# A second MoE whose rows are turned by VectorE's 32x32 blocks, not by TensorE

## The chip, the cores and the metric

The kernel runs on one core of one Trainium2 chip. The metric is the device time of one execution in microseconds (us); the time of a kernel is the median of its runs.

## What is computed

The input x has 8 batches of 1024 rows of 256 numbers, in fp32. The reference applies two layers. The first is a state-space scan and a routed MoE with a shared expert; the second an attention whose softmax runs over its single head, and the MoE that this change touches:

```
x  = x + _L0_attn_ref(xn) + _L0_ffn_ref(xn)
xn = _layernorm(x)
x  = x + _L1_attn_ref(xn) + _L1_ffn_ref(xn)

# _L1_ffn_ref: E = 8 experts, K = 2 per row, capacity = 2 * 8192 / 8 = 2048 rows an expert
scores = softmax(xt @ wg); topv, topi = top_k(scores, 2); topv = topv / sum(topv)
disp[topi, pos] += xt            # rows gathered by expert, those past the capacity dropped
h = relu(einsum('ecm,emh->ech', disp, w1) + b1)      # 256 -> 1024
y = einsum('ech,ehm->ecm', h, w2) + b2               # 1024 -> 256
out = sum(gate * y[topi, pos])
```

## The kernel before

The program is written by hand for each engine's queue, with semaphores, and the order of an engine's instructions is the order of the text. Its first half (about 800 us) makes the first layer, then layer norm, attention and routing of the second; at the end GpSimd has scattered every row to the DRAM tensor `dispatched`, 2048 places per expert, each place 259 numbers long: the 256 of the row, then three by which the result is put back (position, expert, gate).

The second MoE goes through 32 blocks of 512 such places, four blocks per expert. For a block n:

- SyncE loads the 512 places to `fr` (`rows`, L505; two buffers, so it is issued two blocks ahead).
- TensorE turns them (`turn2`, L1377): 8 transposes of 128x128 to PSUM banks 0 and 1, so that the 256 features lie on partitions, as two chunks k of 128.
- ScalarE copies the turned rows to `fTh`, rounded to fp32r (`high`, L960), and VectorE subtracts to get the rest, `fTl` (`low`, L1978). All products are made of three such parts: high by high, high by low, low by high.
- `low` then makes the index list `idxu` and the gate argument of the block from the last three numbers of each place.
- TensorE's `up2` (L1385) makes the 8 hidden tiles of 128x512, 6 matmuls each (L1394). ScalarE takes each through relu to `hf` (L977), VectorE splits it to `hTh` (L2001) and `hTl` (L2002) in `hidden`.
- TensorE's `down2` (L1398) makes the 512x256 result, 96 matmuls (L1407).
- GpSimd has gathered the output rows as they stand (`partial`, L685) to `fp`; VectorE adds the gated bias (L2010) and, when down has ended, the gated result (L2015, `results`); GpSimd scatters the sum back (`put2`, L693).

TensorE's order is up of block n, the turn of block n + 1, down of block n. VectorE's is the hidden tiles of block n, `low` of block n + 1, the results of block n. TensorE may begin up of a block when both `fTl` of it are there.

GpSimd also loads the next expert's weights to `wr` and splits them (`split`, L654): w1 during the third block of an expert and w2 during the fourth, a cast and a subtraction over 128x2048 each. The first gather waits for all eight stores of the residual (L483, `residual_out`); the last four of these stand behind the first two blocks' loads in SyncE's queue. `yb` holds the residual rows, 8 tiles of 128 rows per batch, and isn't read again once a batch is stored.

The lines that the change is about:

```
for k in range(DK):
    for a in range(4):
        last = nc.tensor.transpose(bank[k][:, a * P:(a + 1) * P], fr[:, r, a, k * P:(k + 1) * P], ident[:, :])
last.then_inc(sem("fT_ps"), 1)
```

Of the kernel before, what the change touches and what calls it, by code (L numbers as in the profile page):

```python
# [34 lines left out]
def bass_ssm_moe_then_attention_moe(  # L35
# [8 lines left out]
    P = 128  # L44
# [24 lines left out]
    w1_v = w1_in.rearrange("e (k p) h -> e p k h", p=P)  # L69
# [7 lines left out]
    disp1 = disp[0:E * CAP, :].rearrange("(n t p) c -> n p t c", p=P, t=4)  # L77
# [3 lines left out]
    with ctx:  # L81
# [202 lines left out]
        fr = sb("fr", [P, 2, 4, ROW], f32, cF)  # L284
# [6 lines left out]
        cP.close()  # L291

# [88 lines left out]
        def _(sp):  # L381
# [4 lines left out]
            with nc.allow_non_contiguous_dma(reason="small"):  # L386
# [134 lines left out]
        def _(pool):  # L521
# [127 lines left out]
            def load_w(k, e, r):  # L649

                src = (w1_v, w2_v)[k][ds(e, 1)].rearrange("o p k h -> p (o k) h")
                pool.dma_start(wr[:, :].rearrange("p (k h) -> p k h", k=(DK, HK)[k]), src).then_inc(sem("wr_in"), 16)

            def split(k, e, r):  # L654
                hi, lo = ((w1h, w1l), (w2h, w2l))[k]
                pool.wait_ge(sem("wr_in"), e * 32 + 16 * (k - 1))
# [47 lines left out]
            pool.wait_ge(sem("residual_out"), 16 * NB)  # L704
# [32 lines left out]
        def _(act):  # L737
# [214 lines left out]
            for hi, raw, k in ((w1h0, w1_raw, 1), (w2h0, w2_raw, 2)):  # L952
                act.wait_ge(sem("first_in"), 48)
# [3 lines left out]
            act.wait_ge(sem("first_in"), 48)  # L957
# [21 lines left out]
            act.wait_ge(sem("fT_ps"), 1)  # L979
            for k in range(DK):  # L980
                nc.scalar.activation(fTh[:, k, :], bank[k][:, :], ACT.Copy).then_inc(sem("fTh"), 1)
# [17 lines left out]
        def _(pe):  # L999
# [377 lines left out]
            def turn2(n, r, w):  # L1377
                pe.wait_ge(sem(f"fr_in{r}"), w)
                pe.wait_ge(sem("fTl"), n * 2 + 2)
                for k in range(DK):  # L1380
                    for a in range(4):
                        last = nc.tensor.transpose(bank[k][:, a * P:(a + 1) * P], fr[:, r, a, k * P:(k + 1) * P], ident[:, :])  # L1382
                last.then_inc(sem("fT_ps"), 1)
# [27 lines left out]
            def block2(e, eh2, r, jb, last=False):  # L1411
                n = e * 4 + jb
                up2(e, n, r)
                if not last:

                    turn2(n + 1, (jb + 1) % 2, e * 32 + 16 * ((jb + 1) // 2 + 1))
                down2(e, n, r, jb % 2)

            pe.wait_ge(sem("att_add"), NB)
            turn2(0, 0, 16)  # L1420
# [9 lines left out]
        def _(dve):  # L1430
# [543 lines left out]
            dve.sem_inc(sem("fTl"), 2)  # L1974
# [3 lines left out]
            def low(n, r, w, half):  # L1978

                dve.wait_ge(sem("fTh"), n * 2 + 2)  # L1980
                for k in range(DK):
                    v.tensor_tensor(fTl[:, k, :], bank[k][:, :], fTh[:, k, :], ALU.subtract).then_inc(sem("fTl"), 1)
                dve.wait_ge(sem(f"fr_in{r}"), w)
# [3 lines left out]
                u.mark(v.tensor_tensor(isk[:, :], fr[:, r, :, D + 1], ef[:, ds(n * 4, 4)], ALU.is_equal))  # L1987
                u.run(v.scalar_tensor_tensor(out=idf[:, r, :], in0=fr[:, r, :, D], scalar=0.5, in1=vq1[:, ds(n * 4, 4)], op0=ALU.mult, op1=ALU.mult))
                u.mark(v.scalar_tensor_tensor(out=garg[:, :], in0=isk[:, :], scalar=-0.5, in1=fr[:, r, :, D + 2], op0=ALU.add, op1=ALU.mult))
# [3 lines left out]
                dve.sem_inc(sem("garg"), 1)  # L1993

# [33 lines left out]
            dve.wait_ge(sem("fT_ps"), 1)  # L2028
# [41 lines left out]
```

## Time and profile before

| | us |
|---|---|
| median of 3 runs | 1590.93 |
| lowest, highest | 1588.11, 1595.26 |
| span of the profiled execution | 1588.7 |
| TensorE matmuls busy in it | 1472.2 |
| VectorE busy | 1021.1 |
| GpSimd busy | 836.1 |
| ScalarE busy | 629.3 |

For the profiled execution the profile gives the span, from its first to its last instruction; the second MoE takes the part from about 800 us to the end. Busy times overlap, and a matmul's busy time too overlaps with that of the next, so they don't tell what ends the span. The chain of work that ended last does: it is followed back from the last instruction, at each step to what released it.

### The profile page before, as it was taken

The numbers are of one execution on the slowest core, as the hardware profiler recorded it, in microseconds if no ns is written. First come the engines' busy times: TensorE is split into PE (matmuls) and PEld (weight loads), VectorE is DVE, ScalarE is ACT, GpSimd is POOL, SyncE is SP. The second block draws the span as 40 slices with busy tenths as digits, with TensorE's granted clock in tenths as the row PEclk, the third lists the DMA queues.
The fourth block names the chain that finished last, engine by engine and source line by source line (L and its number), as shares of the span: only waits on it lengthen the run. The fifth ranks groups of instructions, "written<-read, shape, count | busy, mean of one in ns | idle before, by whom it ended". The sixth has DMA issues, their size and how long they took to land.

```text
span 1588.7 us, 34711 instructions
## 1 busy us (share of the span) xinstructions
PE 1472.2 (93%) x11398; PEld 1256.8 (79%) x11399; DVE 1021.1 (64%) x2541; ACT 629.3 (40%) x1441; POOL 836.1 (53%) x782
## 2 busy tenths in 40 slices
PE   6788899999999989998569999999999999999996
PEld 6687878777777766665458998898998988998995
DVE  5674122267777658888766858577585776867663
ACT  4855012356666557766312222233222232232221
POOL 2127776356666615777735446355464454556432
PEclk8999679999999999999779999999999999999998
DMA  6724669855555455667472232222322313232210
GB/s 188 250 80 137 181 185 279 245 167 191 190 178 169 162 183 180 208 215 215 164 232 87 87 116 79 63 78 88 110 74 76 108 62 105 81 114 90 67 48 34
DMA packets 168830, 221.02 MB, mean 139 GB/s; under 512 B 30308, under 2 KB 126636, under 8 KB 168704
## 3 DMA queue, kind: packets, MB, share of 16 engines
q1 hardware_dynamic: 128912, 118.62, 26.0%
q0 software_dynamic: 35680, 100.41, 18.1%
q8 instruction: 85, 1.39, 0.4%
q10 hardware_dynamic: 4112, 0.26, 0.2%
q14 instruction: 41, 0.34, 0.1%
HBM read 133.14 MB, written 87.84 MB: 139 GB/s over the span
## 4 chain that ended last, share of the span: by engine, by line
PE 54%; DVE 5%; issue 2%; DMA 2%; SPq 1%; POOL 1%; ACT 0%; DVEq 0%; POOLq 0%; ACTq 0%
PE bank L1407 23%; PE bank L1394 23%; PE bank L1382 2%; PE bank L1290 1%; PE bank L1295 1%; PE bank L1278 1%; DVE xn L1843 1%; DMA yl<-expert_rows 1%; SPq L452 1%; DVE yb L1854 1%; DVE est L1814 1%; PE bank L1304 1%; PE bank L1340 1%; POOL dispatched L635 0%; PE bank L1269 0%
## 5 line engine op out<-in xcount | busy, mean ns | idle before, releaser
L977 ACT ACTIVATE hf<-bank,b1c 128x512 f32<-128x512 f32 x256 | 176.7, 690 | 542.3 <-PE bank L1394 455.4
L1407 PE MATMUL bank<-w2h,hTh 128*128 128x256 f32 x1024 | 292.3, 285 | 0.0
L1407 PE MATMUL bank<-w2h,hTl 128*128 128x256 f32 x1024 | 289.7, 283 | 0.0
L1407 PE MATMUL bank<-w2l,hTh 128*128 128x256 f32 x1024 | 289.7, 283 | 0.0
L693 POOL DMA_INDIRECT out_dram<-fp,idxu x128 | 131.2, 1025 | 220.4 <-DVEq L2018 183.3
L2002 DVE TENSOR_TENSOR hTl<-hf,hTh 128x512 fp32r<-128x512 f32 x256 | 237.8, 929 | 8.8
L685 POOL DMA_INDIRECT fp<-out_dram,idxu x128 | 135.9, 1062 | 173.5 <-DVEq L1992 86.2
L1394 PE MATMUL bank<-fTh,w1h 128*128 128x512 f32 x512 | 206.7, 404 | 7.8 <-issue 5.1
L1394 PE MATMUL bank<-fTl,w1h 128*128 128x512 f32 x512 | 203.7, 398 | 0.0
L1394 PE MATMUL bank<-fTh,w1l 128*128 128x512 f32 x512 | 203.0, 396 | 0.0
L600 POOL DMA_INDIRECT expert_rows<-ey,eidx x136 | 143.7, 1057 | 106.1 <-DVE ey L1770 68.7
L1407 PEld LDWEIGHTS bank<-w2l,hTh 128*128 128x128 f32 x1024 | 196.5, 192 | 0.0
L1407 PEld LDWEIGHTS bank<-w2h,hTh 128*128 128x128 f32 x1024 | 196.4, 192 | 0.0
L1407 PEld LDWEIGHTS bank<-w2h,hTl 128*128 128x128 f32 x1024 | 196.4, 192 | 0.0
L2001 DVE CAST hTh<-hf 128x512 fp32r<-128x512 f32 x256 | 132.2, 516 | 73.4 <-ACT hf L977 73.4
L580 POOL DMA_INDIRECT dispatched<-xn,slot_u x128 | 127.9, 999 | 69.2 <-issue 43.7
L635 POOL DMA_INDIRECT dispatched<-xn,slot x128 | 125.9, 984 | 56.1 <-issue 35.3
L1204 PE MATMUL bank<-wgu,eT 128*128 x544 | 141.1, 382 | 0.9 <-ACT eT L852 0.5
L2015 DVE SCALAR_TENSOR_TENSOR fp<-bank,grow,fp 128x256 f32<-128x256 f32 x128 | 53.1, 477 | 131.4 <-PE bank L1407 131.4
L1394 PEld LDWEIGHTS bank<-fTh,w1h 128*128 128x128 f32 x512 | 97.7, 191 | 29.8 <-issue 8.6
L1394 PEld LDWEIGHTS bank<-fTl,w1h 128*128 128x128 f32 x512 | 97.4, 190 | 25.1
L1204 PEld LDWEIGHTS bank<-wgu,eT 128*128 128x128 f32 x544 | 101.5, 190 | 18.8 <-issue 5.4
(297 smaller groups left out, 2652.3 us busy)
## 6 DMA issues: line engine op xcount, KB each, us to landing
er<-dispatched SPq DMA_DIRECT2D x34, 518.0 KB
fr<-dispatched SPq DMA_DIRECT2D x32, 518.0 KB, 3.9
th<-conv_kernels SPq DMA_DIRECT2D x32, 512.0 KB, 7.1
yl<-expert_rows SPq DMA_DIRECT2D x16, 1024.0 KB, 7.8
wr<-in_L_ffn_w_dram POOLq DMA_DIRECT2D x14, 1024.0 KB, 5.7
turned_rows<-xt SPq DMA_DIRECT2D x32, 256.0 KB, 2.5
xr<-in_L_attn_x_dram SPq DMA_DIRECT2D x16, 512.0 KB
out_dram<-yb SPq DMA_DIRECT2D x8, 1024.0 KB, 7.5
```

The costliest lines, as they stand in the source:

```text
L580: nc.gpsimd.indirect_dma_start(disp, bass.IndirectOffsetOnAxis(ap=slot_u[:, i, k:k + 1], axis=0), xn[:, i, :], None).then_inc(sem("dispatc ...
L600: nc.gpsimd.indirect_dma_start(yexp, bass.IndirectOffsetOnAxis(ap=eidx[:, r, a, :], axis=0), ey[:, r, a, :], None).then_inc(sem(f"e_out{r} ...
L635: nc.gpsimd.indirect_dma_start(disp, bass.IndirectOffsetOnAxis(ap=slot1[:, i, k:k + 1], axis=0), xn[:, i, :], None).then_inc(sem(f"seconds ...
L685: nc.gpsimd.indirect_dma_start(fp[:, par, j, :], None, o_rows, bass.IndirectOffsetOnAxis(ap=idxu[:, par, j, :], axis=0), bounds_check=N - ...
L693: nc.gpsimd.indirect_dma_start(o_rows, bass.IndirectOffsetOnAxis(ap=idxu[:, par, j, :], axis=0), fp[:, par, j, :], None, bounds_check=N - ...
L977: nc.scalar.activation(hf[:, j % 2, :], bank[2 + j % 2][:, :], ACT.Relu, bias=b1c[:, ds(e, 1), j]).then_inc(sem("hf"), 1)
L1204: last = nc.tensor.matmul(bank[2 + r][:, 0:2 * I], eT[:, r, k, :], w.rearrange("p o i -> p (o i)"), start=(k == 0), stop=(k == DK - 1))
L1394: last = nc.tensor.matmul(o[:, :], wt[r][:, k, w:w + P], xx[:, k, :], start=first, stop=(k == DK - 1 and xx is fTl))
L1407: last = nc.tensor.matmul(o, x, y[r][:, j, :], start=(j == 0 and i == 0 and a % 2 == 0), stop=(j == HK - 1 and i == 2), skip_group_check=True)
L2001: u.run(v.tensor_copy(hTh[:, j, :], hf[:, j % 2, :]))
L2002: v.tensor_tensor(hTl[:, j, :], hf[:, j % 2, :], hTh[:, j, :], ALU.subtract).then_inc(sem("h_lo"), 1)
L2015: u.mark(v.scalar_tensor_tensor(out=fp[:, par, a, :], in0=bank[4 + 2 * par + a // 2][:, (a % 2) * D:(a % 2 + 1) * D], scalar=grow[:, par, ...
```

## The change

TensorE no longer turns the rows, and `turn2` is gone. The load is laid out so that VectorE's transpose, which turns blocks of 32x32 within 32 partitions, gives a usable result. Partitions are taken in four quadrants q of 32. Quadrant q gets columns 64q to 64q + 63 of each of the block's 512 places: place 32g + j goes to partition 32q + j, group g. One transpose per chunk k (64 columns are two chunks of 32) then leaves feature 64q + 32k + c on partition 32q + c, all 512 places along the row. The features of a chunk are in another order than before, so w1 is loaded in that order too, by one DMA per chunk.

A block's load is now four DMAs of 512 pieces of 256 bytes (`fq`) and one of 512 pieces of 12 bytes for the last three numbers (`fm`). The turned rows go to `fx`, which lies in the first half of batch 0's `yb`, so VectorE waits once for that batch's store, which got a semaphore of its own. ScalarE's copy and VectorE's subtraction read `fx` in place of PSUM. In `low` the transposes come first, then the index list, then the subtractions.

```
-    w1_v = w1_in.rearrange("e (k p) h -> e p k h", p=P)
+    w1_v = w1_in.rearrange("e (q k i) h -> e k q i h", q=4, k=DK)
-    disp1 = disp[0:E * CAP, :].rearrange("(n t p) c -> n p t c", p=P, t=4)
+    disp1 = disp[0:E * CAP, D:ROW].rearrange("(n t p) c -> n p t c", p=P, t=4)
+    dispq = disp[0:E * CAP, 0:D].rearrange("(n g j) (q c) -> n q j g c", g=16, j=32, q=4)
-        fr = sb("fr", [P, 2, 4, ROW], f32, cF)
+        fq = sb("fq", [P, 2, 16, 2 * 32], f32, cF)
+        fm = sb("fm", [P, 2, 4, ROW - D], f32, cF)
+        fx = yb[:, 0:4, :].rearrange("p (k a) d -> p k (a d)", k=DK)
...
                     if not first:
-                        sp.wait_ge(sem("fT_ps"), n - 1)
+                        sp.wait_ge(sem("fx"), n * 2 - 2)
+                    for q in range(4):
+                        sp.dma_start(fq[32 * q:32 * q + 32, r, :, :],
+                                     dispq[ds(n, 1), q].rearrange("o j g c -> j (o g) c")).then_inc(sem(f"fq_in{r}"), 16)
+                    if not first:
                         sp.wait_ge(sem("f_idx"), n - 1)
-                    sp.dma_start(fr[:, r, :, :], disp1[ds(n, 1)].rearrange("o p t c -> p (o t) c")).then_inc(sem(f"fr_in{r}"), 16)
+                    sp.dma_start(fm[:, r, :, :], disp1[ds(n, 1)].rearrange("o p t c -> p (o t) c")).then_inc(sem(f"fm_in{r}"), 16)
...
             def load_w(k, e, r):
+                if k == 0:
+                    for j in range(DK):
+                        src = w1_v[ds(e, 1), j].rearrange("o q i h -> (o q) i h")
+                        pool.dma_start(wr[:, j * H:(j + 1) * H], src).then_inc(sem("wr_in"), 16)
...
             def high(n):
-                act.wait_ge(sem("fT_ps"), n + 1)
                 act.wait_ge(sem("h_ps"), n * HK)
                 for k in range(DK):
-                    nc.scalar.activation(fTh[:, k, :], bank[k][:, :], ACT.Copy).then_inc(sem("fTh"), 1)
+                    act.wait_ge(sem("fx"), n * 2 + (k + 1))
+                    nc.scalar.activation(fTh[:, k, :], fx[:, k, :], ACT.Copy).then_inc(sem("fTh"), 1)
...
             def up2(e, n, r):
                 pe.wait_ge(sem("w_split"), e * 4 + 2)
-                pe.wait_ge(sem("fTl"), n * 2 + 4)
+                pe.wait_ge(sem("fTl"), n * 2 + 2)
...
             def low(n, r, w, half):
-                dve.wait_ge(sem("fTh"), n * 2 + 2)
+                dve.wait_ge(sem(f"fq_in{r}"), w * 4)
                 for k in range(DK):
-                    v.tensor_tensor(fTl[:, k, :], bank[k][:, :], fTh[:, k, :], ALU.subtract).then_inc(sem("fTl"), 1)
-                dve.wait_ge(sem(f"fr_in{r}"), w)
+                    v.transpose(fx[:, k, :].rearrange("p (g j) -> p g j", g=16), fq[:, r, :, k * 32:(k + 1) * 32]).then_inc(sem("fx"), 1)
+                dve.wait_ge(sem(f"fm_in{r}"), w)
                 if not isinstance(n, int) or n >= 2:
                     dve.wait_ge(sem(f"f_out{r}"), half * 64)
...
+                for k in range(DK):
+                    dve.wait_ge(sem("fTh"), n * 2 + (k + 1))
+                    v.tensor_tensor(fTl[:, k, :], fx[:, k, :], fTh[:, k, :], ALU.subtract).then_inc(sem("fTl"), 1)
```

On TensorE, between the last up matmuls of the first block and the first down matmuls, there stands before:

```order
L1394 MATMUL bank<-fTh,w1l 128x512
L1394 MATMUL bank<-fTl,w1h 128x512
L1378 ISA
L1379 ISA
L1382 MATMUL bank<-ident,fr 128x128 x8
L1399 REGISTER_ALU
L1407 MATMUL bank<-w2h,hTh 128x256
L1407 MATMUL bank<-w2l,hTh 128x256
```

and now, with L1400 for up and L1413 for down:

```order
L1400 MATMUL bank<-fTh,w1l 128x512
L1400 MATMUL bank<-fTl,w1h 128x512
L1405 REGISTER_ALU
L1413 MATMUL bank<-w2h,hTh 128x256
L1413 MATMUL bank<-w2l,hTh 128x256
```

The eight transposes and the two waits ahead of them have gone, and nothing has come between.

On VectorE, from the last hidden tile of the first block to its results, there stands before:

```order
L2001 CAST hTh<-hf 128x512
L2002 TENSOR_TENSOR hTl<-hf,hTh 128x512
L1982 TENSOR_TENSOR fTl<-bank,fTh 128x512 x2
L1987 TENSOR_TENSOR isk<-fr,ef 128x4
L1988 SCALAR_TENSOR_TENSOR idf<-fr,vq 128x4
L1989 SCALAR_TENSOR_TENSOR garg<-isk,fr 128x4
L1990 TENSOR_TENSOR idxu<-idf,tq 128x4
L2010 SCALAR_TENSOR_TENSOR fp<-b2r,grow,fp 128x256 x4
L2015 SCALAR_TENSOR_TENSOR fp<-bank,grow,fp 128x256 x4
```

and now, where `yb` is the place of `fx`:

```order
L2005 CAST hTh<-hf 128x512
L2006 TENSOR_TENSOR hTl<-hf,hTh 128x512
L1983 STREAM_TRANSPOSE yb<-fq 128x512 x2
L1988 TENSOR_TENSOR isk<-fm,ef 128x4
L1989 SCALAR_TENSOR_TENSOR idf<-fm,vq 128x4
L1990 SCALAR_TENSOR_TENSOR garg<-isk,fm 128x4
L1991 TENSOR_TENSOR idxu<-idf,tq 128x4
L1997 TENSOR_TENSOR fTl<-yb,fTh 128x512 x2
L2014 SCALAR_TENSOR_TENSOR fp<-b2r,grow,fp 128x256 x4
L2019 SCALAR_TENSOR_TENSOR fp<-bank,grow,fp 128x256 x4
```

Two transposes have come in ahead of the index list, and the subtractions have moved behind it.

On SyncE, around the loads of the first two blocks, there stands before:

```order
L491 DMA yl<-expert_rows 128x4x512
L483 DMA out_dram<-yb 128x8x256 x4
L511 DMA fr<-dispatched 128x4x259 x2
L483 DMA out_dram<-yb 128x8x256 x4
L517 UNCONDITIONAL_BRANCH
```

and now:

```order
L494 DMA yl<-expert_rows 128x4x512
L486 DMA out_dram<-yb 128x8x256 x4
L515 DMA fq<-dispatched 32x16x64 x4
L519 DMA fm<-dispatched 128x4x3
L515 DMA fq<-dispatched 32x16x64 x4
L519 DMA fm<-dispatched 128x4x3
L486 DMA out_dram<-yb 128x8x256 x4
```

Ten loads stand where two stood, ahead of the last four stores.

## Rows read from the trace of the kernel before

**Rows 1.** The page, part 4: chain that ended last, by engine and by line

```profile
PE 54%; DVE 5%; issue 2%; DMA 2%; SPq 1%; POOL 1%; ACT 0%; DVEq 0%; POOLq 0%; ACTq 0%
PE bank L1407 23%; PE bank L1394 23%; PE bank L1382 2%; PE bank L1290 1%; PE bank L1295 1%; PE bank L1278 1%; DVE xn L1843 1%; DMA yl<-expert_rows 1%; SPq L452 1%; DVE yb L1854 1%; DVE est L1814 1%; PE bank L1304 1%; PE bank L1340 1%; POOL dispatched L635 0%; PE bank L1269 0%
```

**Rows 2.** The same chain in order of time: start us, us, what

```profile
801.38 3.69 DMA fr<-dispatched
805.16 1.95 PE bank L1382 x8
809.75 14.15 PE bank L1394 x48
...
1004.01 12.73 PE bank L1394 x48
...
1147.03 11.20 PE bank L1394 x48
1159.10 11.52 PE bank L1407 x96
1170.62 11.19 PE bank L1394 x48
...
1563.37 11.53 PE bank L1407 x96
```

**Rows 3.** Timeline, VectorE, plain block: start us, us, engine, line, operation, [idle before, releaser]

```profile
1147.14 1.66 DVE L2015 SCALAR_TENSOR_TENSOR fp<-bank,grow,fp 128x256 f32<-128x256 f32 x4 [6.53 <-PE bank L1407]
```

**Rows 4.** Timeline, VectorE, third block of an expert, with GpSimd's split

```profile
1157.01 4.97 DVE L2002 TENSOR_TENSOR hTl<-hf,hTh 128x512 fp32r<-128x512 f32 x1
1161.90 0.41 DVE L2001 CAST hTh<-hf 128x512 fp32r<-128x512 f32 x1
...
1164.48 0.69 DVE L2002 TENSOR_TENSOR hTl<-hf,hTh 128x512 fp32r<-128x512 f32 x1
1165.09 1.28 DVE L1982 TENSOR_TENSOR fTl<-bank,fTh 128x512 fp32r<-128x512 f32 x2
...
1166.64 0.16 DVE L1990 TENSOR_TENSOR idxu<-idf,tq 128x4 uint32<-128x4 f32 x1
```

**Rows 5.** Timeline, GpSimd: first gather; a gather after a weight load; the split

```profile
819.72 1.07 POOL L685 DMA_INDIRECT fp<-out_dram,idxu  x1 [14.69 <-DMA out_dram<-yb]
...
1139.56 1.20 POOL L685 DMA_INDIRECT fp<-out_dram,idxu  x1 [6.97 <-DVEq L1992]
...
1156.77 4.66 POOL L661 TENSOR_TENSOR w1l<-wr,w1h 128x2048 fp32r<-128x2048 f32 x1
```

**Rows 6.** Timeline, ScalarE, same block: the two copies to fTh

```profile
1163.75 1.07 ACT L965 ACTIVATE fTh<-bank 128x512 fp32r<-128x512 f32 x2
```

**Rows 7.** Timeline, SyncE: issues around b1c's load and at the stage's start

```profile
711.54 0.58 SPq L497 DMA_DIRECT2D b1c<-in_L_ffn_b_dram  x1
712.34 12.48 SPq L452 DMA_DIRECT2D xT<-turned_rows  x1
...
801.38 0.93 SPq L511 DMA_DIRECT2D fr<-dispatched  x2
802.35 8.69 SPq L483 DMA_DIRECT2D out_dram<-yb  x4
```

**Rows 8.** Timeline, VectorE, ahead of the first block

```profile
804.73 2.28 DVE L1971 TENSOR_TENSOR w2l<-w_raw,w2h 128x2048 fp32r<-128x2048 f32 x1
```

**Rows 9.** Windows: stretch, its us, busy us of PE, PEld, DVE, ACT, POOL, granted clock, DMA share, GB/s

```profile
812.00:814.00 2.00, 2.00 (x6) 1.56 (x5) 0.36 (x1) 0.69 (x1) 0.00 (x0) 0.50 1.09 386
```

**Rows 10.** DMA issues: what, queue, count, median us from issue to landing

```profile
fp<-out_dram,idxu POOLq DMA_INDIRECT x128, 2.9
```

**Rows 11.** Timeline, VectorE, first block of an expert

```profile
1117.71 1.69 DVE L2010 SCALAR_TENSOR_TENSOR fp<-b2r,grow,fp 128x256 f32<-128x256 f32 x4 [2.80 <-DMA fp<-out_dram,idxu]
1123.57 1.66 DVE L2015 SCALAR_TENSOR_TENSOR fp<-bank,grow,fp 128x256 f32<-128x256 f32 x4 [4.16 <-PE bank L1407]
```

**Rows 12.** The page, part 3: DMA queue, packets, MB, share of 16 engines' span

```profile
q1 hardware_dynamic: 128912, 118.62, 26.0%
```

More of the change, by code:

```diff
@@ L703, in _ @@
             pool.wait_ge(sem("fp_zero"), 1)
-            pool.wait_ge(sem("residual_out"), 16 * NB)
+            pool.wait_ge(sem("residual_out"), 16 * (NB - 1))
+            pool.wait_ge(sem("batch0_out"), 16)
             partial(0, 0)
@@ L1374, in _ @@
             end_att(NB - 1, NB)
[L1377 to L1383, printed above, removed]
             def up2(e, n, r):
                 pe.wait_ge(sem("w_split"), e * 4 + 2)
-                pe.wait_ge(sem("fTl"), n * 2 + 4)
+                pe.wait_ge(sem("fTl"), n * 2 + 2)
                 for j in range(HK):
@@ L1413, in block2 @@
                 up2(e, n, r)
-                if not last:
-                    turn2(n + 1, (jb + 1) % 2, e * 32 + 16 * ((jb + 1) // 2 + 1))
                 down2(e, n, r, jb % 2)
             pe.wait_ge(sem("att_add"), NB)
-            turn2(0, 0, 16)
             with pe.Fori(0, E // 2 - 1) as t:
@@ L1973, in _ @@
             dve.sem_inc(sem("h_lo"), 2)
-            dve.sem_inc(sem("fTl"), 2)
             dve.sem_inc(sem("fy_free"), 2)
@@ L1978, in low @@
             def low(n, r, w, half):
-                dve.wait_ge(sem("fTh"), n * 2 + 2)
+                dve.wait_ge(sem(f"fq_in{r}"), w * 4)
                 for k in range(DK):
-                    v.tensor_tensor(fTl[:, k, :], bank[k][:, :], fTh[:, k, :], ALU.subtract).then_inc(sem("fTl"), 1)
-                dve.wait_ge(sem(f"fr_in{r}"), w)
+                    v.transpose(fx[:, k, :].rearrange("p (g j) -> p g j", g=16), fq[:, r, :, k * 32:(k + 1) * 32]).then_inc(sem("fx"), 1)
+                dve.wait_ge(sem(f"fm_in{r}"), w)
                 if not isinstance(n, int) or n >= 2:
                     dve.wait_ge(sem(f"f_out{r}"), half * 64)
-                u.mark(v.tensor_tensor(isk[:, :], fr[:, r, :, D + 1], ef[:, ds(n * 4, 4)], ALU.is_equal))
-                u.run(v.scalar_tensor_tensor(out=idf[:, r, :], in0=fr[:, r, :, D], scalar=0.5, in1=vq1[:, ds(n * 4, 4)], op0=ALU.mult, op1=ALU.mult))
-                u.mark(v.scalar_tensor_tensor(out=garg[:, :], in0=isk[:, :], scalar=-0.5, in1=fr[:, r, :, D + 2], op0=ALU.add, op1=ALU.mult))
+                u.mark(v.tensor_tensor(isk[:, :], fm[:, r, :, 1], ef[:, ds(n * 4, 4)], ALU.is_equal))
+                u.run(v.scalar_tensor_tensor(out=idf[:, r, :], in0=fm[:, r, :, 0], scalar=0.5, in1=vq1[:, ds(n * 4, 4)], op0=ALU.mult, op1=ALU.mult))
+                u.mark(v.scalar_tensor_tensor(out=garg[:, :], in0=isk[:, :], scalar=-0.5, in1=fm[:, r, :, 2], op0=ALU.add, op1=ALU.mult))
                 u.run(v.tensor_tensor(idxu[:, r, :, 0], idf[:, r, :], tq1[:, ds(n * 4, 4)], ALU.add))
@@ L1993, in low @@
                 dve.sem_inc(sem("garg"), 1)
+                for k in range(DK):
+                    dve.wait_ge(sem("fTh"), n * 2 + (k + 1))
+                    v.tensor_tensor(fTl[:, k, :], fx[:, k, :], fTh[:, k, :], ALU.subtract).then_inc(sem("fTl"), 1)
             def hidden(n):
@@ L2026, in block2 @@
                 results(e, n, r, jb % 2, e * 128 + 64 * (jb // 2 + 1))
-            dve.wait_ge(sem("fT_ps"), 1)
+            dve.wait_ge(sem("batch0_out"), 16)
             low(0, 0, 16, 0)
```

19 lines of the change are left out of this document (10 added, 9 removed).

## The prediction, on record before the changed kernel ran

> **What bounds the kernel now.** I read the chain that ended last first. It gives TensorE 54% of the span, and its two largest lines are the second MoE's matmuls, L1394 (up) and L1407 (down), 23% each; the transposes of L1382 have 2% [rows 1]. In order of time the chain shows the second MoE as one unbroken alternation: 48 up matmuls, a gap, 96 down matmuls, then the next block's up at the very moment at which the last down ended (1147.03 + 11.20 = 1158.23; down from 1159.10 for 11.52 to 1170.62, where the next up begins) [rows 2]. The gap of 0.87 us is the time of the eight transposes that turn the next block. So in this stage (32 blocks from 809.75 to 1574.90) nothing but TensorE sets the pace: a block costs 11.20 + 0.87 + 11.52 = 23.59 us. Two breaks at the back edge of TensorE's loop (one ends at 1004.01) are not touched. I then looked at how much room the engines have that get the work: in a plain block VectorE waits 6.53 us for the end of down [rows 3], but in the blocks in which GpSimd splits the next expert's weights its subtraction stands still for 4.97 us behind GpSimd's 4.66 us subtraction [rows 4, 5], and there the room is small. Those decide.
>
> **Removed: TensorE's turns.** 31 turns of a block lie between an up and a down, each 0.87 us on the path: 31 x 0.87 = 27.0 us. The 32nd, the first (1.95 us at 805.16), belongs to the start, below. The program's order leaves nothing in that place, and down's first matmul waits only for a hidden tile that was ready some 10 us earlier.
>
> **Added: two transposes on VectorE per block, and a new order there.** 64 instructions of 128x512 fp32. The trace has none. From above I bound one by four passes over the data at the subtraction's 0.69 us, 2.8 us, from below by the cast over as many elements, 0.41 us. I take 0.69 us, the nearer row, a subtraction in fp32 over the same 512 elements [rows 4], and 1.28 us for a pair, as the old pair of L1982 took. The Trainium skill, Vector Engine (DVE) Microarchitecture Reference, section 3.8 (The reshape front-end and per-opcode configuration), says that the 32x32 array is "Pipelined to sustain one element per cycle per lane". By that a transpose is an estimated 512 cycles and a fixed part, and the sum stays what it is; no row here shows it.
>
> The tight case, counted from an up that starts at 0 (1147.03 in the trace): GpSimd's split ends at +14.4 (1156.77 + 4.66) [rows 5], VectorE catches up, and its last hidden tile is done at +18.1 (1165.09) [rows 4]. Before, the subtractions fTl were done 1.28 us after that. Now come the transposes (+18.1 to +19.4), ScalarE's two copies behind them (1.07 us [rows 6], the first from +18.8, done at about +20.0), meanwhile the four index instructions (0.5 us, from the end of the old pair at 1166.37 to 1166.80, to +19.9), and only then fTl, to +21.3. TensorE needs it at 11.20 + 11.52 = +22.7. Spare: 1.3 us. In the next block GpSimd's split stands about 1.0 us later in the block, since the indices come no earlier while the block is 0.87 us shorter; but one more hidden tile (0.41 + 0.69 us) is then done ahead of it, and I take 0.2 us off: spare 1.1 us. There are 7 x 2 = 14 such blocks. In plain blocks there are 6.53 - 0.87 - 1.28 = 4.4 us left [rows 3]. So I cost these edits at nothing; the cover is the down phase, and beyond 1.1 us of excess each further us costs 14 us. The index instructions now stand ahead of fTl together with two waits, one for the index load (issued two blocks ahead) and one for the previous block's stores (issued by GpSimd ahead of its split); both should be met long before VectorE gets there.
>
> **ScalarE and GpSimd.** ScalarE reads SBUF in place of PSUM; I leave its 1.07 us for two copies, in a stretch where it is otherwise idle until the next up. GpSimd issues one more weight load per expert in a place where it then waits 6.97 us for indices [rows 5], several times an issue; if that cover were gone, the gathers behind it would come later by the issue, about a microsecond. Nothing on the path.
>
> **The loads.** A block's 512 rows come as 2048 pieces of 256 bytes and 512 of 12 bytes in place of 512 of 1036. In steady state they are issued two blocks (45 us) ahead, so their own time is hidden. What they do to others is a rival below.
>
> **The start of the stage.** Before: load at 801.38, 3.69 us to land, the turn from 805.16, then copies and subtractions, first matmul at 809.75 [rows 2]. Now the load is four issues and a fifth for the indices. SyncE's issue (L452) behind the 8192 four-byte pieces of b1c (8 experts x 1024) was held 12.48 us, 1.52 ns a piece [rows 7]; by that 2048 pieces take 3.1 us and land at 801.38 + 3.1 + 3.7 = 808.2 (VectorE is free at 807.0 [rows 8]). Transposes to 809.5, the second copy and the indices to 810.1, fTl to 811.4, first matmul at 811.5: 1.8 us later than before. If an issue costs 0.46 us as the two fr loads did (0.93), VectorE sets the start, and it is 0.6 us later; if it costs 2.17 us as the four stores did (8.69), the index load lands at 813.8 and the first matmul comes at 815.6, 5.9 us later.
>
> TensorE's granted clock stood at 0.50, the 1.2 GHz level, when the stage began [rows 9], and the first up took 14.15 us in place of 11.2, so it lost 3.0 us to that level, after TensorE had stood idle but for the eight transposes. Now those don't run ahead either. At the loop's restart, after a break of a few us, the up took 12.73 us and lost 1.5 [rows 2]. I leave the loss as it was, and keep 1.4 us less (as at the restart) and 3.0 us more (twice the old loss) as its bounds.
>
> Behind it, the first gather of partial sums waits for the last stores (819.72 [rows 5]), which stand behind the loads in SyncE's queue: 5120 pieces in place of two loads are 7.8 against 0.9 us, so 826.6; with the four gathers (1.07 us each and gaps, 5 us), 2.9 us to land [rows 10] and 1.7 us of VectorE that is 836.2, against the end of the first down at 811.5 + 14.15 + 11.52 = 837.2. Covered by 1.0 us; without the cover it costs its excess, once.
>
> **Sum.** 1588.7 (the profiled span) - 27.0 + 1.8 = 1563.5. That span is 2.2 us below the median of the runs, 1590.93, so the time to compare is 1565.7. With the start's bounds: from 1565.7 - 1.2 - 1.4 = 1563.1 to 1565.7 + 4.1 + 3.0 = 1572.8.
>
> **The rivals.** *Transposes somewhat dear:* at 1.75 us each (between my 0.69 and the bound of 2.8) a split block's fTl comes 2 x 1.06 = 2.1 us later, 0.9 us past the mean spare of 1.2; 14 x 0.9 = 13 us: 1578. For it: no row of the operation. Against: all rows of VectorE over 512 elements lie between 0.41 and 0.69 us when undisturbed.
>
> *Transposes very dear, the slower case:* at 2.75 us they come 4.1 us later, 2.9 us past the spare in each of the 14 split blocks: 41 us, and 1565.7 + 41 = 1607. It decides from 2(t - 0.69) - 1.2 = 25.2 / 14, at t = 2.2 us: VectorE's chain then takes TensorE's place in those blocks and gives the whole gain back.
>
> *Small pieces hold up the gathers:* at an expert's first block VectorE waited 2.80 us for the gathered rows and then had 4.16 us until down ended [rows 11], 3.3 us with the shorter block. If a 256-byte piece holds a DMA engine as long as the queue's mean packet, 26.0% x 16 x 1588.7 us / 128912 = 51 ns [rows 12], a load takes 2048 x 51 / 16 = 6.6 us; if the gathers stood behind all of it, results come 3.3 us late at 7 expert starts, up to 23 us: 1589. Against: the packets would be a quarter as long, and a gather issued before the load needn't wait for it. The Trainium skill, DMA: Bandwidth & Descriptors, section Specifications, asks for at least 512 bytes in a transfer for full rate, and says that below this there is a read-modify-write. By it the pieces lose rate, which is this rival; the trace shows no 256-byte load.
>
> *That it does not do what it says* I leave out: TensorE's order has no turn left in this stage.
>
> **How the numbers follow.** Forecast 1565.7 with 0.80 (1563 to 1573); dear transposes 1578, 0.09; held gathers up to 1589, 0.06; very dear transposes 1607, 0.05. The range of 8 in 10 takes the forecast's bounds and, for most of the second, reaches from 1561 to 1576. About 0.5% (8 us) is what a measurement of this kernel can tell from no change, so faster means under 1583: 0.80 + 0.09 + about half of 0.06, 0.92; same 0.03; slower 0.05.
>
> **What would show it.** Right: the chain alternates up and down without a gap, 22.7 us a block; the line of the transposes reads 0.6 to 0.75 us; the first up begins near 811.5; no wait of up for fTl. Wrong: idle time before up, ended by VectorE's fTl, in the third and fourth block of an expert (transposes dear); VectorE waiting over 6 us for gathered rows at an expert's first block (pieces); a first up after 815 (issues).

## The result and the profile after

The changed kernel takes 1578.43 us (1575.95 to 1580.28), the kernel before, in the runs beside it, 1593.1; the ratio is 0.9917, interval 0.9891 to 0.9943. It is faster by 0.8%, but the time lies above the forecast range of 1561 to 1576. The profiled execution spans 1578.3 us against 1588.7, so 10.4 us are gone, where 27.0 were to leave the stage and 1.8 to come on at its start.

The page of the changed kernel, queue q1 of part 3, the chain by line of part 4, and two loads of part 6, the rows' and w1's by GpSimd (number of loads, KB each, median us from issue to landing):

```profile
q1 hardware_dynamic: 196488, 118.63, 30.4%
...
PE bank L1413 23%; PE bank L1400 23%; PE bank L1304 1%; PE bank L1309 1%; PE bank L1292 1%; SPq L501 1%; DVE xn L1845 1%; SPq L455 1%; DMA yl<-expert_rows 1%; PE bank L1318 1%; DVE yb L1871 1%; DVE yb L1856 1%; DVE est L1816 1%; PE bank L1354 1%; PE bank L1283 0%
...
fq<-dispatched SPq DMA_DIRECT2D x128, 128.0 KB, 4.0
...
wr<-in_L_ffn_w_dram POOLq DMA_DIRECT2D x14, 512.0 KB, 7.3
```

Up (L1400) and down (L1413) hold the chain as before, and the 2% of the turn are gone [rows 1]. New is `SPq L501` with 1%: SyncE stands on the chain at an issue that was not there before. The chain in order of time (start us, us, what):

```profile
714.20 16.84 SPq L501
731.15 12.28 SPq L455
743.47 6.24 DMA yl<-expert_rows
...
826.70 13.97 PE bank L1400 x48
840.67 11.51 PE bank L1413 x96
852.17 11.19 PE bank L1400 x48
863.36 11.52 PE bank L1413 x96
...
1552.96 11.53 PE bank L1413 x96
```

**The second MoE did what was forecast.** 840.67 + 11.51 is where the next up begins: a block costs 22.71 us, without the 0.87 us of the turn [rows 2]. From the first up to the end of the last down the stage takes 1564.49 - 826.70 = 737.8 us; before it was 1574.90 - 809.75 = 765.15. That is 27.4 us less. (In the runs below the stage takes 760.9 to 765.3 us with the turns and 736.2 to 739.1 without, so half a us of agreement is partly luck.) What follows the last down takes 13.8 us in both.

**But the stage begins late.** The first up starts at 826.70 in place of 809.75, and its load is issued at 817.68 in place of 801.38, 16.3 us later. So the loss lies ahead of the stage that the change is about. The timeline of SyncE in the changed kernel:

```profile
712.36 1.28 SPq L499 DMA_DIRECT2D w_raw<-in_L_ffn_w_dram  x2
713.68 0.48 SPq L500 DMA_DIRECT2D w_raw<-in_L_ffn_w_dram  x1
714.20 16.84 SPq L501 DMA_DIRECT2D b1c<-in_L_ffn_b_dram  x1
731.15 12.28 SPq L455 DMA_DIRECT2D xT<-turned_rows  x1
743.47 0.47 SPq L494 DMA_DIRECT2D yl<-expert_rows  x1
...
817.68 1.94 SPq L515 DMA_DIRECT2D fq<-dispatched  x4
819.66 0.49 SPq L519 DMA_DIRECT2D fm<-dispatched  x1
```

Read it beside [rows 7]. This is where SyncE, in the layer ahead (the pass n == 13 over its half batches), issues the first expert's w1 (L499), w2 (L500) and the biases `b1c` (L501), and then goes on with that layer's own loads, `xT` and `yl`. Before, b1c's issue took 0.58 us and only xT's was held, 12.48 us; yl went out 724.86 - 710.59 = 14.3 us after w1. Now b1c's issue itself is held for 16.84 us, xT's for 12.28 behind that, and yl goes out 31.1 us after w1. Of the 16.3 us, 1.8 were there at w1's issue already (712.36 against 710.59, in code that the change leaves alone). The edit made at this place is w1's load: two DMAs, one per chunk, each with its 128 source rows given as 4 runs of 32, in place of one over 128 rows.

What the late yl does shows in VectorE's timeline, at the first instruction that reads it (in brackets the idle time ahead of it and what ended it). Before:

```profile
734.90 1.68 DVE L1843 SCALAR_TENSOR_TENSOR xn<-yl,gates,xn 128x256 f32<-128x256 f32 x4 [1.83 <-DMA yl<-expert_rows]
```

In the changed kernel:

```profile
749.72 1.68 DVE L1845 SCALAR_TENSOR_TENSOR xn<-yl,gates,xn 128x256 f32<-128x256 f32 x4 [14.79 <-DMA yl<-expert_rows]
```

VectorE stands idle for yl 13.0 us longer than before.

The timeline of VectorE in the changed kernel, at the stage's start and in the third and fourth blocks of an expert, where GpSimd splits weights:

```profile
821.03 2.29 DVE L1973 TENSOR_TENSOR w2l<-w_raw,w2h 128x2048 fp32r<-128x2048 f32 x1
823.24 1.30 DVE L1983 STREAM_TRANSPOSE yb<-fq 128x512 f32<-128x512 f32 x2
...
1151.49 1.66 DVE L2019 SCALAR_TENSOR_TENSOR fp<-bank,grow,fp 128x256 f32<-128x256 f32 x4 [4.67 <-PE bank L1413]
...
1171.58 1.36 DVE L1997 TENSOR_TENSOR fTl<-yb,fTh 128x512 fp32r<-128x512 f32 x2 [0.43 <-ACT fTh L979]
...
1182.11 2.54 DVE L2005 CAST hTh<-hf 128x512 fp32r<-128x512 f32 x1
...
1194.92 1.29 DVE L1997 TENSOR_TENSOR fTl<-yb,fTh 128x512 fp32r<-128x512 f32 x2 [0.42 <-ACT fTh L979]
```

At the start the two transposes begin when VectorE ends its split of w2, not when a load lands. In the third block fTl is done at 1172.94, and the next up begins at 1174.09; in the fourth it is done at 1196.21, and down ends at 1196.80. The groups of instructions in the stage (busy us, mean ns of one, idle before):

```profile
L1997 DVE TENSOR_TENSOR fTl<-yb,fTh 128x512 fp32r<-128x512 f32 x64 | 41.6, 691 | 12.5 <-ACT fTh L979 12.2 <-ACT fTh L995 0.4
L1983 DVE STREAM_TRANSPOSE yb<-fq 128x512 f32<-128x512 f32 x64 | 41.5, 687 | 0.0
```

### The profile page after: what moved, and what is told of

The parts are those of the page before. It is cut to its first block, busy times and chain, and to the rows that moved or that the text cites. A ratio compares the mean times of both kernels' runs of the same rounds, so it can differ in the third digit from the quotient of the medians.

```text
span 1578.3 us, 34672 instructions
## 1 busy us (share of the span) xinstructions
PE 1447.4 (92%) x11141; PEld 1232.7 (78%) x11143; DVE 1061.9 (67%) x2605; ACT 634.6 (40%) x1441; POOL 847.2 (54%) x789
## 3 DMA queue, kind: packets, MB, share of 16 engines
q1 hardware_dynamic: 196488, 118.63, 30.4%
q0 software_dynamic: 41168, 100.43, 19.7%
## 4 chain that ended last, share of the span: by engine, by line
PE 52%; DVE 6%; SPq 2%; issue 2%; DMA 1%; ACT 1%; POOL 1%; DVEq 0%; POOLq 0%; ACTq 0%
PE bank L1413 23%; PE bank L1400 23%; PE bank L1304 1%; PE bank L1309 1%; PE bank L1292 1%; SPq L501 1%; DVE xn L1845 1%; SPq L455 1%; DMA yl<-expert_rows 1%; PE bank L1318 1%; DVE yb L1871 1%; DVE yb L1856 1%; DVE est L1816 1%; PE bank L1354 1%; PE bank L1283 0%
## 5 line engine op out<-in xcount | busy, mean ns | idle before, releaser
L1413 PE MATMUL bank<-w2h,hTl 128*128 128x256 f32 x1024 | 290.0, 283 | 0.0
L1413 PE MATMUL bank<-w2l,hTh 128*128 128x256 f32 x1024 | 290.0, 283 | 0.0
L1413 PE MATMUL bank<-w2h,hTh 128*128 128x256 f32 x1024 | 290.0, 283 | 0.0
L1400 PE MATMUL bank<-fTh,w1h 128*128 128x512 f32 x512 | 206.8, 404 | 29.5 <-DVE fTl L1997 24.6
L698 POOL DMA_INDIRECT fp<-out_dram,idxu x128 | 144.0, 1125 | 165.1 <-issue 88.0
L1400 PE MATMUL bank<-fTl,w1h 128*128 128x512 f32 x512 | 203.8, 398 | 0.0
L1400 PE MATMUL bank<-fTh,w1l 128*128 128x512 f32 x512 | 202.9, 396 | 0.0
L1413 PEld LDWEIGHTS bank<-w2l,hTh 128*128 128x128 f32 x1024 | 196.6, 192 | 1.4
L1413 PEld LDWEIGHTS bank<-w2h,hTh 128*128 128x128 f32 x1024 | 196.6, 192 | 1.4
L1413 PEld LDWEIGHTS bank<-w2h,hTl 128*128 128x128 f32 x1024 | 196.6, 192 | 0.0
L2005 DVE CAST hTh<-hf 128x512 fp32r<-128x512 f32 x256 | 135.5, 529 | 66.2 <-ACT hf L991 63.7
L1400 PEld LDWEIGHTS bank<-fTh,w1h 128*128 128x128 f32 x512 | 97.6, 191 | 51.5 <-issue 30.3
L1400 PEld LDWEIGHTS bank<-fTl,w1h 128*128 128x128 f32 x512 | 97.4, 190 | 25.1
L1400 PEld LDWEIGHTS bank<-fTh,w1l 128*128 128x128 f32 x512 | 97.8, 191 | 22.0
```

Source lines behind the costliest of these rows:

```text
L698: nc.gpsimd.indirect_dma_start(fp[:, par, j, :], None, o_rows, bass.IndirectOffsetOnAxis(ap=idxu[:, par, j, :], axis=0), bounds_check=N - ...
L1400: last = nc.tensor.matmul(o[:, :], wt[r][:, k, w:w + P], xx[:, k, :], start=first, stop=(k == DK - 1 and xx is fTl))
L1413: last = nc.tensor.matmul(o, x, y[r][:, j, :], start=(j == 0 and i == 0 and a % 2 == 0), stop=(j == HK - 1 and i == 2), skip_group_check=True)
L2005: u.run(v.tensor_copy(hTh[:, j, :], hf[:, j % 2, :]))
```

## The experiments

The theory: w1's source order of 4 x 32 makes its two DMAs slow, and what SyncE issues next waits for them. Against it stand that the number of DMAs does it, that b1c's load with its many small pieces does, and that any source cut in two dimensions does. All runs are read in one table. Each ratio is to the kernel before in the same round of runs, where it took 1588.38 us (e1 to e4), 1587.67 (e5 to e8) and 1591.58 (e9, e10); between rounds the ratios are compared, not the times. The last four columns come from one profiled execution each. "Held" is the time from w1's first issue on SyncE to yl's issue, "idle for yl" how long VectorE then stands waiting for that load, "to the stage" the time from w1's first issue to the first load of the second MoE; they leave out where the first half happened to stand. The last column is from the first up to the end of the last down.

| kernel | us | ratio to before, interval | held | idle for yl | to the stage | stage |
|---|---|---|---|---|---|---|
| before | | | 14.3 | 1.8 | 90.8 | 765.2 |
| changed | 1578.43 | 0.9917, 0.9891 to 0.9943 | 31.1 | 14.8 | 105.3 | 737.8 |
| e1: changed, w1 by quadrants | 1568.06 | 0.9876, 0.9847 to 0.9905 | 16.4 | 2.3 | 91.4 | 737.9 |
| e2: before, w1 in two DMAs | 1590.95 | 1.0016, 0.9995 to 1.0037 | 14.8 | 0.9 | 90.5 | 765.0 |
| e3: before, w1 by 4 x 32 | 1601.92 | 1.0086, 1.0061 to 1.011 | 30.9 | 14.6 | 103.9 | 763.6 |
| e4: changed, b1c later | 1574.95 | 0.9915, 0.9887 to 0.9944 | 16.5 | 11.0 | 101.0 | 736.2 |
| e5: before, w1 by 16 x 8 | 1594.06 | 1.0038, 1.0013 to 1.0063 | 16.1 | 1.9 | 91.3 | 765.3 |
| e6: before, w1 by 2 x 64 | 1605.71 | 1.0118, 1.0096 to 1.014 | 35.8 | 19.3 | 109.1 | 764.9 |
| e7: e1 and e4 together | 1565.65 | 0.9857, 0.9834 to 0.9881 | 2.9 | none | 89.4 | 739.1 |
| e8: before, b1c later | 1591.0 | 1.0017, 0.9997 to 1.0038 | 2.2 | none | 90.5 | 760.9 |
| e9: e1, one more transpose | 1581.77 | 0.9926, 0.9901 to 0.9951 | 19.3 | 11.0 | 102.4 | 747.8 |
| e10: e1, two more | 1607.22 | 1.0095, 1.0064 to 1.0125 | 18.0 | 8.8 | 99.0 | 766.6 |

**e1: the changed kernel with w1's 128 rows by quadrants.** Four loads, one for each quadrant's 32 partitions, so that no source begins with a dimension of 4:

```
-for k in range(DK):
-    sp.dma_start(w1_raw[:, k, :], w1_v[0, k])
+for q in range(4):
+    sp.dma_start(w1_raw[32*q:32*q+32, :, :], w1_in[0].rearrange("(q k i) h -> q i k h", q=4, k=DK)[q])
```

> The changed kernel, with the first expert's w1 loaded by four DMAs, one per quadrant of 32 partitions, in place of two whose source starts with a dimension of 4; everything else is as in the changed kernel. Theory A (each of the two loads runs on only 4 of the 16 DMA engines, so the b1c pieces behind them wait on those four): the issues of SyncE from the w1 load to the yl load shrink from 31 us to about 14 us as before, the second MoE starts some 14 us earlier, and the time is about 1564 us. Theory B (one DMA more ahead of b1c fills SyncE's queue, so that b1c's own issue is held): with four loads the hold stays or grows, and the time is 1578 us or more.

SyncE in e1:

```profile
715.13 1.76 SPq L499 DMA_DIRECT2D w_raw<-in_L_ffn_w_dram  x4
716.93 0.43 SPq L501 DMA_DIRECT2D w_raw<-in_L_ffn_w_dram  x1
717.40 0.60 SPq L502 DMA_DIRECT2D b1c<-in_L_ffn_b_dram  x1
718.10 13.43 SPq L455 DMA_DIRECT2D xT<-turned_rows  x1
731.57 0.48 SPq L494 DMA_DIRECT2D yl<-expert_rows  x1
```

b1c's issue takes 0.60 us again, VectorE waits 2.3 us for yl in place of 14.8, and the stage begins 91.4 us after w1 in place of 105.3, though w1 now comes in four DMAs where there were two: theory A, with less gain than the 14 us expected. The median is 10.4 us lower; by the ratios, 0.9876 against 0.9917, it is 0.4% or some 6.5 us, and their intervals just overlap. The clearer proof in the times is e3.

**e2 and e3: the kernel before, with only w1's load changed.** e2 splits it in two by chunk with 128 rows each; e3 gives it the changed kernel's 4 runs of 32.

```
-sp.dma_start(w1_raw[:, :, :], w1_v[0])
+for k in range(DK):
+    sp.dma_start(w1_raw[:, k, :], w1_v[0][:, k, :])       # e2
+    sp.dma_start(w1_raw[:, k, :], w1_q[0, k])             # e3, w1_q: "e (q k i) h -> e k q i h", q=4
```

> The kernel before, with the first expert's w1 loaded by two DMAs, one per chunk of 128 rows, in the old row order, in place of one; nothing else. Theory A (too few DMA engines): 128 rows in one dimension still go over all engines, so no change, 1593 us. Theory B (one DMA more in the queue): b1c's issue is held as in the changed kernel, and the time is 13 to 17 us above before, about 1607 us.

> The kernel before, with the first expert's w1 loaded by the changed kernel's two DMAs (source 4 x 32 rows each); nothing else, so expert 0's first product is made of rows in another order than its weights. Theory A (too few DMA engines): the hold of 29 us appears here too, and the time is about 1607 us. Theory B (one DMA more) says the same, 1607 us; if neither holds and the loss comes from elsewhere in the change, 1593 us.

SyncE in e3:

```profile
714.06 1.29 SPq L497 DMA_DIRECT2D w_raw<-in_L_ffn_w_dram  x2
...
715.92 16.43 SPq L499 DMA_DIRECT2D b1c<-in_L_ffn_b_dram  x1
732.46 12.42 SPq L452 DMA_DIRECT2D xT<-turned_rows  x1
```

The number of DMAs costs nothing that shows (e2, ratio 1.0016). The 4 x 32 order alone makes the kernel before 0.9% slower (e3, 13.5 us, its interval well above 1): it rebuilds the changed kernel's rows, 16.43 and 12.42 us, in a kernel that has none of the other edits.

**e5 and e6: which property of that order.** The same edit in the kernel before with 16 runs of 8 rows, and with 2 runs of 64.

```
+w1_q = w1_in.rearrange("e (q k i) h -> e k q i h", q=16, k=DK)    # e5; q=2 in e6
```

> The kernel before, with the first expert's w1 loaded by two DMAs whose source is 16 runs of 8 rows (in place of 4 runs of 32); nothing else, so expert 0's first product is made of rows in another order than its weights. Theory A (the load goes over as many DMA engines as its source's first dimension allows): 16 engines, so no long hold, about 12 to 14 us of issue behind b1c, and the time of before, 1588 us. Rival C (any source that is cut in two dimensions is slow to issue or to run): the hold of 29 us as with 4 x 32, and 1602 us.

> The kernel before, with the first expert's w1 loaded by two DMAs whose source is 2 runs of 64 rows; nothing else, so expert 0's first product is made of rows in another order than its weights. Theory A: 2 engines, so twice the time on them that 4 had; b1c's own issue, held 16.4 us with 4 x 32, is held 25 to 30 us, and the time is 10 to 14 us above the 1602 us of 4 x 32, about 1614 us. Rival C: as with 4 x 32, 1602 us.

SyncE in e5:

```profile
711.65 0.59 SPq L499 DMA_DIRECT2D b1c<-in_L_ffn_b_dram  x1
712.34 13.44 SPq L452 DMA_DIRECT2D xT<-turned_rows  x1
```

and in e6:

```profile
708.23 11.50 SPq L498 DMA_DIRECT2D w_raw<-in_L_ffn_w_dram  x1
719.78 13.44 SPq L499 DMA_DIRECT2D b1c<-in_L_ffn_b_dram  x1
733.32 9.43 SPq L452 DMA_DIRECT2D xT<-turned_rows  x1
```

With 16 runs the hold on b1c is gone, though the source is cut in two dimensions just as much; with 2 runs it is worse, and even w2's issue waits. So the number of runs in the source's first dimension decides, and not that it is cut. e5's time is still 0.4% above before, and no column of the table shows where. e6 costs less than was expected of half the engines: yl goes out 4.9 us later than in e3, and by the ratios the time is some 5 us longer, where 10 to 14 had been looked for.

The windows agree, taken over the 4 us from w1's first issue: stretch, its us, busy us of PE, PEld, DVE, ACT, POOL, granted clock, DMA share, GB/s. Changed kernel:

```profile
712.36:716.36 4.00, 3.93 (x23) 3.29 (x21) 3.54 (x14) 1.73 (x2) 3.19 (x4) 1.00 0.40 54
```

Kernel before:

```profile
710.59:714.59 4.00, 3.94 (x23) 3.29 (x21) 3.54 (x14) 1.74 (x2) 3.19 (x4) 1.00 0.75 164
```

The 16 DMA engines are busy 0.40 of that time in place of 0.75. In e3 it is 0.37, in e6 0.25, in e1, e2 and e5 0.71 to 0.86. In the next 4 us, with w2's load under way too, the changed kernel stands at 0.97. The Trainium skill, DMA: Bandwidth & Descriptors, section Why a DMA increments its semaphore by 16 and not by 1, states that a DMA is spread over the largest number of engines, at most 16, that divides the size of the slowest dimension on both sides. By it the sources of 128 and of 16 x 8 rows use 16 engines, 4 x 32 uses 4 and 2 x 64 uses 2. The runs agree in order (held 14.8, 16.1, 30.9 and 35.8 us; shares of 0.78, 0.71, 0.37 and 0.25 from e2, e5, e3 and e6); which engine carried which packet no row here shows.

**e4: the changed kernel with b1c's load behind the loop.** Is it b1c's 8192 pieces, queued behind the slow w1, that hold SyncE?

```
-                        sp.dma_start(b1c[:, :, :], ...)      # in the pass n == 13
+                sp.dma_start(b1c[:, :, :], ...)              # behind the loop over n
```

> The changed kernel, with b1c's load of 8192 four-byte pieces moved behind the last yl load in SyncE's queue. Theory A: w1 is still on 4 engines, some 13 us of data there, but the issue of the next loads is no longer held by b1c; the hold of 29 us falls to a few us of issue, the yl load then lands when the four engines are through, near 730 us, and the time falls by 12 to 16 us to about 1564 us. Theory B (queue places): the same or up to 29 us less, 1550 to 1564 us. If b1c has no part in it the time stays at 1578 us.

It came out at 1575, not 1564, with the changed kernel's ratio (0.9915 against 0.9917): a miss. SyncE in e4:

```profile
714.55 14.56 SPq L455 DMA_DIRECT2D xT<-turned_rows  x1
729.16 1.45 SPq L494 DMA_DIRECT2D yl<-expert_rows  x1
```

With b1c gone xT's issue is held 14.56 us instead, and yl takes long to land, in the chain of e4:

```profile
729.16 17.06 DMA yl<-expert_rows
```

against 6.24 us in the changed kernel. VectorE waits 11.0 us for it, and the stage starts 101.0 us after w1. So whatever SyncE issues next waits for the slow w1; b1c was only the first in line.

**e7 and e8: both mended, and the kernel before with b1c later.** e7 has the edits of e1 and e4, e8 has e4's alone on the kernel before.

> The changed kernel with the first expert's w1 loaded by quadrant (four DMAs) and b1c's load moved behind the last yl load in SyncE's queue. With w1 on all engines, nothing then stands between the weights and the next two loads, which the chain before showed held 12.5 us. Theory: the yl load lands 8 to 12 us sooner than with w1 by quadrant alone, and the time is 1556 to 1562 us. If the landing of the weights themselves (2 MB, some 5 us) takes the place of the hold, 1564 us.

> The kernel before, with b1c's load moved behind the last yl load in SyncE's queue; nothing else. It gives the second MoE's start without the hold and with TensorE's turns still there. Theory: 8 to 12 us less than before, 1577 to 1581 us, and 25 to 27 us more than the changed kernel with both loads mended.

SyncE in e8, where nothing holds xT any longer (0.37 against the 12.48 us of [rows 7]):

```profile
712.17 0.37 SPq L452 DMA_DIRECT2D xT<-turned_rows  x1
712.58 1.48 SPq L491 DMA_DIRECT2D yl<-expert_rows  x1
```

Yet e8 is as fast as before (1.0017), and e7 only 2.4 us under e1, which the two intervals don't separate. Both had been expected to win 6 to 12 us: misses that show what the hold is worth. It costs about what VectorE then waits for yl. In e7 and e8, with hardly a hold, VectorE doesn't wait and the way to the stage is 89.4 and 90.5 us. In all twelve profiles of the table, that way less the wait is 89.0 to 91.4 us. Holds of 14 to 16.4 us leave 0.9 to 2.3 us to wait, so the work of that layer covers nearly all of them; holds of 31 to 36 us leave 14.6 to 19.3. The hold alone doesn't fix the wait, as e4 and, below, e9 and e10 show: it counts when yl lands. Before, 1.8 us of wait were there already, so nothing was left to cover a longer hold.

e7 is the fastest of these kernels, with a ratio of 0.9857 to the kernel before, and its interval (up to 0.9881) lies wholly under the changed kernel's (from 0.9891).

**e9 and e10: how much room VectorE has left.** e1 with one, and with two, more transposes in every block, ahead of the two that are wanted:

```
+u.run(v.transpose(spare, fq[:, r, :, :].rearrange("p g (k c) -> p (g k) c", k=DK)))    # e9 once, e10 twice
```

> The changed kernel with the first w1 load by quadrants (1568 us before), and one more VectorE transpose of 128x512 in each block, between the two that are wanted and their copies, into a spare half of the turned tile (its result is used by nothing). Question: how much room the split blocks really have. Theory A (the room is what the changed kernel's trace shows, 1.15 us in an expert's third block and 0.6 us in the fourth): the extra 0.69 us and its hand-over fit in the third block and miss by 0.1 to 0.7 us in the fourth, so 0 to 5 us longer: 1568 to 1573, with the fourth block's up waiting for VectorE's fTl. Rival B (VectorE's part is coupled to the next block and eats more): 10 us longer or more, 1578 and up.

> The same with two more transposes in each block, 1.3 to 1.4 us. Theory A: past the room in both split blocks of an expert, by 0.2 us in the third and 0.8 us in the fourth, that is 7 x 1.0 = 7 us or, with delays that carry into the next block, up to 14 us over the kernel without extra transposes: 1575 to 1582; the up of the third and fourth blocks waits for VectorE's fTl. Rival C (the room is larger than the trace shows, as the waits before the hidden tiles shrink): 1568 to 1571, and no up waits for fTl.

The extra transpose that ran covers both chunks, 128x1024, and takes 1.24 us, not the 0.69 us that the expectations reckon with. e9 takes 1581.77 us (ratio 0.9926, 0.9901 to 0.9951), e10 1607.22 (1.0095, 1.0064 to 1.0125). The stage takes 747.8 and 766.6 us, 9.9 and 28.6 more than e1's. The rest of their longer profiled executions lies ahead of the stage, where their program is that of e1: yl goes out 19.3 and 18.0 us after w1, lands late, and VectorE waits 11.0 and 8.8 us for it where e1 waited 2.3. Where that comes from is not shown. So a load of w1 by quadrants doesn't keep yl in time in every execution, and part of what e1 won may be luck. What up waits for in the stage behind its first block (us in total, times, longest), in e9:

```profile
PE bank L1401 <- DVE fTl L2001: 8.1, 9, 1.8
```

and in e10:

```profile
PE bank L1401 <- DVE fTl L2001: 19.7, 11, 2.2
```

e1 has no such wait. VectorE in e9, third and fourth block of an expert:

```profile
886.65 1.24 DVE L1985 STREAM_TRANSPOSE yb<-fq 128x1024 f32<-128x1024 f32 x1
...
889.98 1.29 DVE L2001 TENSOR_TENSOR fTl<-yb,fTh 128x512 fp32r<-128x512 f32 x2 [0.36 <-ACT fTh L980]
...
910.84 1.24 DVE L1985 STREAM_TRANSPOSE yb<-fq 128x1024 f32<-128x1024 f32 x1
...
914.16 1.29 DVE L2001 TENSOR_TENSOR fTl<-yb,fTh 128x512 fp32r<-128x512 f32 x2 [0.36 <-ACT fTh L980]
```

fTl is done at 891.27 and 915.45, and the ups begin 0.14 us later. So the place is the one that A names: only the split blocks wait, and in plain ones fTl is still done 4.6 to 5.0 us ahead. The size is the rival's, for two reasons. The extra instruction was dearer than assumed; and the two blocks do not each have a room of their own. VectorE runs almost without a break from the third block's split to the fourth's end, so what it loses in the third it still lacks in the fourth: here the third's up comes 0.13 us late and the fourth's 1.47, where a room of its own would have left the fourth some 0.5. As an estimate, the two additions, 2 x 1.27 us with the gap between instructions, meet one room, that of the fourth block, 0.7 us less the hand-over's 0.13. That is 2.0 us in each of five experts; in the other two the fourth block ends at a break of TensorE's loop, has 3.1 to 3.4 us and hides all but the third block's 0.3. The sum is 10.4 us against 9.9 measured; for e10 the same count gives 26 against 28.6. That the first sum comes so near is luck: the waits for fTl alone are 8.1 us in e9 and 19.7 in e10, and where the rest of the stage's loss arises was not traced.

## Why the prediction was wrong

**What bounds the kernel, and what the turns were worth, held.** The stage is up and down without a gap but for the loop's two breaks, 22.7 us a block, and 27.0 us were forecast to leave it where 27.4 did.

**The transposes.** Taken at 0.69 us, the nearest row, they measured 687 ns beside the subtraction's 691; the bounds of 0.41 and 2.8 us were not needed, and both rivals of dear transposes fall; that the measured 1578 is the time of the first of them is chance. The Trainium skill's rate of an element per lane and cycle, which the prediction set beside the row (Vector Engine (DVE) Microarchitecture Reference, section 3.8), agrees so far: 512 elements took what the subtraction over 512 takes.

**The room in the split blocks.** Forecast 1.3 us in the third block and 1.1 in the fourth; over the stage fTl was done 1.15 to 1.30 us and 0.7 to 1.0 us ahead of up (3.1 and 3.3 in the two fourth blocks that end at a break), of which the hand-over takes 0.14. In the fourth VectorE comes to the split later than counted: its four casts ahead of it take 0.53 to 0.63 us in place of the 0.42 of others, and the one that meets GpSimd's cast takes 2.54 us, 2.06 in the third block. Why the four are longer is not shown; GpSimd's stores run beside them, but before, with the same stores beside them, they took 0.43. It cost nothing, since some room was left. The rule given with it, that each further us costs 14 us, fits from e9 to e10, where 1.27 us more a block cost 18.7; but the cost begins sooner than at 1.1 us of excess, since the two blocks share one room. As an estimate from these rows, a transpose dearer by 0.14 us (0.57 us for four transposes) to 0.3 us (a straight line through e9 and e10) would have begun to cost time. In plain blocks 4.4 us were forecast and 4.67 measured.

**The loads of the steady state.** Each of a block's four loads, 512 pieces of 256 bytes, lands 4.0 us (median) after its own issue, where the one old load took 3.9. The rival of held gathers falls: at an expert's first block VectorE waits 1.50 us for the gathered rows, not over 6. The Trainium skill's 512 bytes (DMA: Bandwidth & Descriptors, Specifications) shows in no row of this stage: the queue's share rose from 26.0 [rows 12] to 30.4%, and nothing on the chain waited for that.

**The start of the stage.** From the load's issue to the first up it is 826.70 - 817.68 = 9.02 us, before 8.37: 0.65 us more where 1.8 were taken. It is the case of the lower bound: four issues cost 1.94 us, about 0.49 each, and VectorE, at work on w2 until 823.3, set the start. The first up lost 13.97 - 11.2 = 2.8 us, where 3.0 had been kept from before; the granted clock stood at 0.50, the 1.2 GHz level, here too. The first gather, in GpSimd's timeline, started

```profile
839.45 1.47 POOL L698 DMA_INDIRECT fp<-out_dram,idxu  x1 [18.11 <-DMA out_dram<-yb]
```

21.8 us after the load, where 25.2 had been counted, and was covered.

**The step that failed** is the list of what is added: "GpSimd issues one more weight load per expert", it says of the weights, and "Nothing on the path". The first expert's w1 does not come by GpSimd. SyncE loads it, a hundred us ahead of the stage, in the middle of the layer before; the diff changes that DMA too, and no term of the sum stands for it. Its cost is in the rows: yl goes out 31.1 us after w1 and not 14.3. The prediction's row of b1c was right beside it, and was used only for a price per piece [rows 7]. Two things were in reach: that b1c's load and xT's are issued right behind the edited load on the same queue [rows 7], and that xT's issue and yl's load are in the chain [rows 1]. GpSimd's w1 loads, in the same order of 4 x 32, are off the path as forecast; they land in 7.3 us (median of 512 KB each), its unchanged w2 loads of 1 MB in 7.2, so what the order costs is shown for SyncE's queue alone. The prediction's own sign, "a first up after 815 (issues)", did come true, at 826.70, but for another reason than it names: the stage's own issues cost 2.4 us.

The account closes on that step. The profiled span was to be 1563.5 and is 1578.3, 14.8 more. The first up was to begin at 811.5 and began at 826.70, 15.2 late; the stage gave 0.4 more than forecast. Those 15.2 are the 16.3 us by which the load came later, less the 1.15 us by which the start was cheaper than taken. Of the 16.3, 1.8 is where the first half stood and 14.5 the longer way from w1 to the stage (105.3 against 90.8), 13.0 of it VectorE's longer wait for yl. e1 changes that load alone, and its stage begins 91.4 us after w1, about as before. e3 shows the same loss without the rest of the change. With the load by quadrants the time, 1568.06, lies 2.4 us above the forecast; by its ratio, 0.9876 of 1590.93, it would be 1571.2 or 5.5 above, still inside the range.

Not settled is why two runs of 64 cost so little more than four of 32, which of the queue's limits makes the next issue wait, and why yl landed late in e9 and e10: the trace shows issues held, not the queue.

## What to carry to other kernels

Price every DMA that a diff touches at the place where it is issued, also where a changed layout reaches it only through a shared view such as `w1_v`; then read which issues stand behind it on the same queue, and which of them is on the chain. A load whose source begins with a small dimension (4 x 32 where 128 rows stood) can be written as several loads over whole partition groups: here that gave back 6 to 10 us for one line. A hold under existing cover shows in the trace as a long row and costs next to nothing, until the next few us are added; its price is the wait of the engine that needs the held load. And spare times of one engine in successive blocks don't add up, when it has no break between them.

## What had not been expected of the hardware

- Two loads of 0.5 MB each, with 128 source rows as 4 x 32, held b1c's issue for 16.4 to 16.8 us; as 2 x 64 they held w2's for 11.5 and b1c's for 13.4; as 16 x 8, or as 128 rows, b1c's took 0.6. b1c's own load, 8192 pieces of 4 bytes, held the issue of xT behind it for 12.3 to 16.3 us (9.4 in e6), and in e8, with that load moved away, xT's issue took 0.37.
- Each source row of w1 is 4 KB long, so w1's hold is not one of small pieces, and in e4 it holds xT's issue (14.56 us) with b1c's pieces gone; the 256-byte pieces that the prediction feared cost nothing that shows.
- A transpose of 128x1024 in fp32 takes 1.24 us and of 128x512 0.69: VectorE turns 32x32 blocks at the pace of a subtraction.
